# At most three single-value gathers in flight on GpSimd, each on its own semaphore

**Profiler page.** The page is one execution under the profiler, slowest core; times in us unless marked ns, Lnnn a source line. Parts: engine busy times, 40 slices in busy tenths (PEclk is TensorE's granted clock), DMA queues, the critical chain, the costliest instruction groups (busy, mean ns, idle before and its releaser), DMA issues.

```text
span 485.5 us, 5194 instructions
## 1 busy us (share of the span) xinstructions
PE 359.6 (74%) x1650; PEld 215.5 (44%) x1650; DVE 323.7 (67%) x813; ACT 202.1 (42%) x451; POOL 178.9 (37%) x180
## 2 busy tenths in 40 slices
PE   1661221003999999999899999964698999999992
PEld 1220000001554544444458877743465565656551
DVE  2994000001489867749877778767879999999965
ACT  4840000003655545230245545331123557576784
POOL 7777777750000000100000000027767768787000
PEclk9995555555999999999999999995898999999997
DMA  7995000001153439923175111127656656666213
GB/s 276 380 340 184 0 0 0 0 0 27 59 175 96 165 115 237 234 63 74 61 251 186 68 46 67 63 76 202 197 149 190 183 156 197 196 205 195 69 45 136
DMA packets 34758, 65.11 MB, mean 134 GB/s; under 512 B 15648, under 2 KB 16800, under 8 KB 32672
## 3 DMA queue, kind: packets, MB, share of 16 engines
q1 hardware_dynamic: 25632, 42.45, 26.2%
q0 software_dynamic: 9088, 22.20, 16.7%
HBM read 53.50 MB, written 8.52 MB: 128 GB/s over the span
## 4 chain that ended last, share of the span: by engine, by line
DVE 28%; issue 28%; POOL 22%; PE 15%; DMA 3%; ACT 2%; another core or an unknown queue 0%; POOLq 0%; DVEq 0%; SPq 0%
POOL pr L520 16%; PE ps L807 11%; DVE adjT L1934 7%; POOL adjT L599 5%; DVE arenaC L1801 2%; DVE ps L1859 2%; DVE adjT L1799 2%; DVE ps L1852 2%; DVE arenaA L1865 2%; DVE stage L1924 1%; PE ps L796 1%; PE ps L667 1%; DMA arenaA<-in_x_dram,curi 1%; DMA adjT<-seqtab,eidx 1%; DVE stats L1738 1%
## 5 line engine op out<-in xcount | busy, mean ns | idle before, releaser
L629 PE MATMUL ps<-arenaB,adjT 128*128 128x512 f16 x512 | 125.3, 397 | 66.6 <-issue 36.4
L629 PEld LDWEIGHTS ps<-arenaB,adjT 128*128 128x128 f16 x512 | 50.4, 101 | 134.9 <-issue 50.2
L520 POOL DMA_INDIRECT pr<-in_adj_dram,aidx x79 | 77.2, 977 | 23.9 <-issue 23.9
L599 POOL DMA_INDIRECT adjT<-seqtab,eidx x64 | 78.3, 1223 | 19.5 <-issue 19.5
L921 PE MATMUL ps<-adjT,stage 128*128 128x264 f32 x256 | 69.8, 422 | 19.3 <-DVE adjT L1934 11.5
L1283 DVE TENSOR_TENSOR arenaA<-iota,halves 128x2048 f16<-128x2048 f16 x15 | 18.3, 1222 | 90.2 <-ACT halves L969 84.2
L921 PEld LDWEIGHTS ps<-adjT,stage 128*128 128x128 f32 x256 | 50.9, 206 | 41.8 <-DVE ps L1859 16.0
L978 ACT COPY adjT<-ps 128x1024 f16<-128x1024 f16 x22 | 21.4, 1013 | 109.8 <-remote 83.1
L599 POOL DMA_INDIRECT adjT<-seqtab,near x16 | 17.2, 1075 | 130.5 <-DMA seqtab<-arenaA 121.7
L807 PE MATMUL ps<-stage 128*128 128x272 f32 x256 | 61.5, 394 | 0.2 <-ACT stage L1064 0.2
L834 PE MATMUL ps<-adjT 128*128 128x512 f32 x120 | 54.0, 592 | 0.0
(11 more groups left out here) (274 smaller groups left out, 490.4 us busy)
## 6 DMA issues: line engine op xcount, KB each, us to landing
stage<-in_adj_dram SPq DMA_DIRECT2D x16, 1024.0 KB
seqtab<-arenaA SPq DMA_DIRECT2D x16, 264.0 KB, 2.0
arenaA<-in_x_dram SPq DMA_DIRECT2D x4, 1024.0 KB, 7.4
out_dram<-arenaC SPq DMA_DIRECT2D x16, 256.0 KB
arenaB<-in_x_dram SPq DMA_DIRECT2D x1, 1536.0 KB, 10.6
pr<-in_adj_dram,aidx POOLq DMA_INDIRECT x79
arenaC<-in_L_gnn_Wq_dram SPq DMA_DIRECT2D x1, 1024.0 KB
arenaC<-in_L_gnn_Wk_dram SPq DMA_DIRECT2D x1, 1024.0 KB
```

The costliest lines, as they stand in the source:

```text
L520: g.indirect_dma_start(out=avals[:, t:t + 1], out_offset=None, in_=adj_flat, in_offset=bass.IndirectOffsetOnAxis(ap=aidx[:, t:t + 1], axis ...
L599: g.indirect_dma_start(out=Grow[:, b % GR, k, :], out_offset=None, in_=seqtab, in_offset=bass.IndirectOffsetOnAxis(ap=source, axis=0)).the ...
L629: ins = t.matmul(bank(4 + b % 2), adjT[:, b, j, :], xsplit[:, w, j, :], start=(j == 0 and w == 0), stop=(j == NB - 1 and w == 1))
```

**Starting point.**

| | before |
|---|---|
| time, median of 3 | 489.14 us |
| time of the profiled execution | 487.35 us |
| its span | 485.5 us |
| TensorE busy (granted clock over the span) | 359.6 us, 74% (0.885) |
| VectorE busy | 323.7 us, 67% |
| ScalarE busy | 202.1 us, 42% |
| GpSimd busy | 178.9 us, 37% |
| DMA, mean | 134 GB/s |

**Task.**

```
# layer 0, for the E = 10000 pairs (sub, obj)
q = (x[sub] @ Wq.T + bq);  k = (x[obj] @ Wk.T + bk)      # 8 heads of 64
att = (q * k).sum(-1) / sqrt(64)
scores = zeros(8, n, n).at[:, sub, obj].set(att)
scores = where(adj == 0, -inf, scores);  diagonal = 1e-07
x = layernorm(x + (softmax(scores, 2).sum(0) / 8) @ x)
# layer 1
seq = x @ W_seq                                          # 16 heads of 32
scores = leaky_relu(score1[i] + score2[j]), only where adj[i, j] != 0
x = layernorm(x + elu(softmax(scores) @ seq @ W_out + b_out))
```

**Modification.** The one semaphore of the single-value gathers becomes three, used in turn. Ahead of gather t, from the fourth on, GpSimd waits until gather t - 3 has landed. VectorE waits for the full count on each of the three.

```diff
--- before.py
+++ after.py
@@ -52,6 +52,7 @@
     FEWER = P // 2
     LAST = NB - 4
     SENT = 11
+    FLIGHT = 3
     AGAIN = ((0, 4), (4, 6), (6, 10), (10, 16))
     assert N * N < FAR < 2 ** 23
 
@@ -203,7 +204,8 @@
         c_pr, c_w, c_b = sem("c_pr"), sem("c_w"), sem("c_b")
         c_x = [sem(f"c_x{q}") for q in range(4)]
         c_row = [sem("c_row0"), sem("c_row1")]
-        c_av, c_we, c_a12 = sem("c_av"), sem("c_we"), sem("c_a12")
+        c_av = [sem(f"c_av{k}") for k in range(FLIGHT)]
+        c_we, c_a12 = sem("c_we"), sem("c_a12")
         masks, cleared, idx_made = sem("masks"), sem("cleared"), sem("idx_made")
         high_done, low_done = sem("high_done"), sem("low_done")
         w_turned, w_evac_a = sem("w_turned"), sem("w_evac_a")
@@ -517,9 +519,11 @@
             g.tensor_copy(identh[:], ident[:]).then_inc(masks, 1)
             pool.wait_ge(idx_made, 1)
             for t in range(T):
+                if t >= FLIGHT:
+                    pool.wait_ge(c_av[t % FLIGHT], 16 * (t // FLIGHT))
                 g.indirect_dma_start(out=avals[:, t:t + 1], out_offset=None, in_=adj_flat,
                                      in_offset=bass.IndirectOffsetOnAxis(ap=aidx[:, t:t + 1], axis=0)
-                                     ).then_inc(c_av, 16)
+                                     ).then_inc(c_av[t % FLIGHT], 16)
             g.tensor_copy(nearer[:], before[:]).then_inc(masks, 1)
             g.memset(lower[:], 0.0).then_inc(masks, 1)
             pool.wait_ge(masks, 13)
@@ -1313,7 +1317,8 @@
                     v.tensor_reduce(Wa[:, :, k, :], wtmp, X, ALU.add).then_inc(wa_made, 1)
 
             def count_pairs():
-                dve.wait_ge(c_av, 16 * T)
+                for k in range(FLIGHT):
+                    dve.wait_ge(c_av[k], 16 * len(range(k, T, FLIGHT)))
                 link(v.tensor_tensor(scan[:, 0, :], prf[:, :, 0], prf[:, :, 1], ALU.not_equal))
                 link(v.tensor_tensor(avals[:], avals[:], scan[:, 0, :], ALU.mult))
                 v.tensor_reduce(nval[:, 0:1], avals[:], X, ALU.add)
```

**Forecast.** The prediction took the first quarter to be bound by neither arithmetic nor bandwidth, but stalled by a queue of unfinished gathers. Its sum was 489 - 73 + 2 = 418 us, range 406 to 475.

**Effect.** The edit saved 11.4% of the run time.

The changed kernel takes 433.51 us (median of 4 runs, 432.19 to 434.47) against 489.17 us for the kernel before on the same chip: ratio 0.8865, 95% interval 0.8844 to 0.8887, so 55.7 us less. The profiled execution has a span of 431.1 us against 485.5.

What follows compares the result with a forecast made beforehand.

Steps and rivals of the forecast that it cites:

- Where the time is: First quarter: no program-order wait for gathered values; GpSimd's 79 gathers, issued from 4.8 to 105.7 us, fill the interval.
- How the cap acts: Early gathers: unfinished ones queue and starve other engines after some 22; capping lists block 4 from about 46 us, not 119.
- The comparison with the later gathers: Later gathers, bounded to 15 in flight by their buffers, show no such stall, though one takes 1223 ns against 977.
- What the end of the stall returns: From 35 to 119 us: 84 us holding about 13 us of TensorE work becomes 10 to 13, returning 71 to 74.
- The gathers stay hidden or cost a few us: Gathers end near 106 to 120 us, VectorE's count moves from 195 to about 122; 2 us charged.
- The way to slower: Every gather starves the others however few queued; stall stays, 79 landing waits of some 0.3 us, about 513 us; slower 0.18.

**Why the prediction was right or wrong.**

The prediction was 418 us, in a range of 406 to 475, and faster by over 0.2%; the kernel took 433.5 us instead of 489.2. That the time fell into the range is in part luck: the mechanism was not the one given, and two terms missed in opposite directions.

**Main cause.** The change makes GpSimd issue its 79 single-value gathers more slowly, every 1.72 us in the mean instead of 1.28, and that ends a stall in which the unbroken stream of issues kept TensorE, ScalarE and VectorE from running. Shown: the kernel before with only a small GpSimd copy put between the gathers, so that they come every 1.71 us, with one semaphore and no limit in flight, took 434.55 us, the time of the change. The three semaphores without the waits took 490.39 us. How the stream holds the other engines up is not shown.

**Where the time is.** The prediction took the hole between 33 and 119 us for a stall that belongs to the gathers, not for a wait that the program asks for. That was right: with the change TensorE works 55.04 of the 55.7 us between 50.0 and 105.7, against 8.75.

**How the cap acts.** The prediction read the stall as "a queue of unfinished gathers that starves the other engines", which a cap shortens. This step failed. Before the change, three or fewer gathers were issued and not yet moved, counted by packets every 4 us, and about one deep in the stall; a limit of nine in flight never made GpSimd wait and left 487.74 us. The cap of three works because a landing often takes longer than the issue of the next two gathers: GpSimd waits 25 times for one, 36.1 us in all, and so slows down. By the prediction's reading nine would have done as well, since it took 15 for harmless; that three was chosen is the luck in the forecast.

**The comparison with the later gathers.** The gathers of layer 1 run without a stall, and the prediction put that down to their limit of 15 in flight. Their row in the profile held another reading: 1223 ns each with 19.5 / 64 = 0.30 us of issue time ahead of each is one gather in 1.53 us, and all 80 of them, from 324.6 to 447.5 us, came one in 1.56 us; 1.53 us is also the closest pace at which the copies between the first gathers left the others running. The first gathers of the kernel before came every 1.28 us. Two rows that differ in two things were read for one of them. No run tested the later gathers, and their mean hides runs at 1.25 us between slower gathers of some 2 us.

**What the end of the stall returns.** Predicted 71 to 74 us; the listing of block 13 starts 81.82 us earlier, 76.85 us of it gained by the listing of block 4 and 4.97 behind it. The prediction put 73 us into its sum, 8.8 us too little.

**The gathers stay hidden or cost a few us.** This is the term that moved the sum. The prediction let them end near 106 to 120 us and charged 2 us. The last was issued at 139.2 us, and VectorE, ready for the values at 142.19 - 28.59 = 113.6 us, waited 28.59 us. The prediction allowed for "some waiting under the loads"; in fact the waits were the working part of the change, and they added 28.6 us to GpSimd's idle time, beside 5.9 us in the gathers themselves. With 81.8 and 28.6 us in place of 73 and 2, the sum is 489 - 81.8 + 28.6 = 435.8 us, 2.3 us from the time.

**The way to slower.** The prediction's rival, in which every gather starves the others however few are queued, has the right half in it: the number queued is not what counts. But it expected the stall to stay under a cap, and it does not, because the cap slows the stream.

**What to carry to other kernels.**

When several engines creep at once with "issue" as the releaser, look for an engine that issues without a pause, and test its pace by itself: a small operation between the issues costs one edit and needs no theory of queues. Before blaming a queue, count issued work against the packets that moved. And when a stream is slowed, price its new end against the first use of what it brings: here 28.6 of the 81.8 us gained were lost there.

**What the runs showed of the hardware.**

Indirect gathers of 128 single values, issued by GpSimd back to back (0.94 us each and 0.30 us of issue time), held up engines that at that time waited for nothing of theirs. The time followed the mean pace: 488.37 us at one in 1.28 us, 465.16 at 1.39, 434.55 at 1.71. The DMA engines were not busy meanwhile (share 0.02 from 50.0 to 105.7 us), so bandwidth is not the cause. In the stall TensorE started one matmul about every 2.8 us with nothing but "issue" ahead of it:

```profile
55.34 0.58 PE L629 MATMUL ps<-arenaB,adjT 128*128 128x512 f16 x1 [2.22 <-issue]
58.14 0.58 PE L629 MATMUL ps<-arenaB,adjT 128*128 128x512 f16 x1 [2.22 <-issue]
```

That looks like instructions that arrive late, but late fetching is not the reason as far as the two instruction queues show. In the kernel before no packet began on them between 33.1 and 133.1 us, and yet in the 14.1 us from 119.0 to 133.1 TensorE worked 13.49 us, VectorE 7.38 and ScalarE 7.05: what they ran there had been fetched by the time the stall began. How the stream holds the other engines up was not settled.

The Trainium skill (Runtime: NRT & Kernel Launch, Instruction fetch mechanics) says that each sequencer fetches its instructions over a DMA queue of its own in blocks of 16 KiB. The profile's page of the kernel before shows packets of that size on one of its two instruction queues (17 packets, 0.28 MB, so 16.5 KB each) and of half of it on the other (21 packets, 0.17 MB, 8.1 KB each).

The recorded end of a gather on GpSimd is not its landing. With the change the fourth gather, which waits for the first, started at 11.30 us, while the first was recorded from 4.78 for 1.11 us: under the loads of the start a landing took over 5 us more (11.30 - 5.89). The Trainium skill (Perfetto Trace Analysis, DMA Instruction — SWDGE (GPSIMD)) states the rule, that the profiler's end there is the end of descriptor generation; the trace agrees, with these numbers.
